# Where 128x128 transposes stand in an attention pipeline on one core

### What does this kernel compute?

```python
qh, kh, vh = split(q @ Wq.T), split(k @ Wk.T), split(v @ Wv.T)
scores = einsum('bhqd,bhkd->bhqk', qh, kh) / sqrt(16)
scores = where(mask_pad == 0, -1e20, scores)
scores = tril(scores)
scores = where(scores == 0, -1e20, scores)
out = einsum('bhqk,bhkd->bhqd', softmax(scores), vh)
out = out.transpose(0, 2, 1, 3).reshape(8, 256, 256) @ Wo.T + bo
return layer_norm(out + q, gamma, beta)
```

### What was edited?

Four transposes turn a batch's 256x256 `attn` into columns. Before, all four ran in a row behind the scores of an even step, into bank Bk, and ScalarE copied them out at once. Now, for batches 0 to 4 (even steps 4 to 12), the two of the first row tile run between the two parts of an even step's scores, into bank A, and ScalarE copies them out; the two of the second row tile run one in an even step and one in the following odd step, each ahead of `spread_max`, into bank Bk, and VectorE copies each out behind the bias. The check of the denominators (`check_den`) moves from the end of an odd step on VectorE to between `score_max` and `score_bias` of the next even step. The last two filled batches keep the four in a row.

```diff
@@ scores
                 late_keys(3).then_inc(s_late, 1)
+                if j == 0 and m < M - 2 and has(b - 2):
+                    columns_in_gap(b - 2)
                 after(pe, s_exp, 2 * m)
                 early_keys(2, slice(0, 1))
@@ TensorE
+            def columns_in_gap(b):
+                after(pe, s_yx, b)
+                pe.wait_ge(s_attn, b * T + 1)
+                for c in range(C):
+                    last = nc.tensor.transpose(A[:, c * P:(c + 1) * P], attn[:, 0, c * P:(c + 1) * P], ident[:, :])
+                last.then_inc(s_gap, 1)
+            def columns_ahead(b, j, m):
+                pe.wait_ge(s_oa, m)
+                pe.wait_ge(s_attn, (b + 1) * T)
+                nc.tensor.transpose(Bk[:, P:2 * P], attn[:, 1, j * P:(j + 1) * P], ident[:, :]).then_inc(s_cols, 1)
             def out_project(b, bank):
-                pe.wait_ge(s_aTc, b + 1)
+                pe.wait_ge(s_colsc, 2 * b + 1)
+                pe.wait_ge(s_gapc, b + 1)
                 for i in range(T):
                     for c in range(C):
+                        if i == T - 1 and c == C - 1:
+                            pe.wait_ge(s_colsc, 2 * b + 2)
@@ TensorE, the loop of steps
-                if j == 0 and has(b - 2):
-                    attn_to_columns(b - 2, Bk)
                 if j == 0 and b < L:
...
                     after(pe, s_yx, b - 2)
+                    after(pe, s_gapc, b - 1)
                     project_k(b + 1, A)
...
                 if m != 1 and m != 3:
+                    if has(b - 2):
+                        columns_ahead(b - 2, j, m)
                     spread_max(m)
@@ ScalarE
                 elif j == 0 and has(b - 2):
-                    take_attn(b - 2, Bk)
+                    act.wait_ge(s_gap, b - 1)
+                    after(act, s_y, (b - 2) * T)
+                    nc.scalar.copy(attnT[:, :, 0:P], A[:, 0:S].rearrange("p (c s) -> p c s", c=C)).then_inc(s_gapc, 1)
@@ VectorE
+            def take_columns(b, j):
+                dve.wait_ge(s_cols, 2 * b + j + 1)
+                after(dve, s_y, b * T)
+                nc.vector.tensor_copy(attnT[:, j, P:S], Bk[:, P:2 * P]).then_inc(s_colsc, 1)
...
                     aggregate(b - 3)
+                if j == 0 and has(b - 2):
+                    check_den(b - 2)
                 score_bias(m)
+                if has(b - 2):
+                    take_columns(b - 2, j)
...
                     divide(b - 1, j)
-                    if j == 1 and m < M - 3:
-                        check_den(b - 1)
```

More of the change, by code:

```diff
@@ L307, in cross_attention_layer_norm_kernel @@
             "s_s", "s_max", "s_zero", "s_tr", "s_bias", "s_exp", "s_tri", "s_pv", "s_o")
-        s_t, s_den, s_rden, s_attn, s_okd, s_aT, s_aTc = sems("s_t", "s_den", "s_rden", "s_attn", "s_okd", "s_aT", "s_aTc")
+        s_t, s_den, s_rden, s_attn, s_okd, s_aT, s_aTc, s_cols, s_colsc, s_gap, s_gapc = sems("s_t", "s_den", "s_rden", "s_attn", "s_okd", "s_aT", "s_aTc", "s_cols", "s_colsc", "s_gap", "s_gapc")
         s_xbo, s_y, s_yx, s_st, s_agg, s_var, s_rstd, s_shift, s_z0, s_z1, s_z = sems(
@@ L606, in attn_to_columns @@
             def attn_to_columns(b, bank):
+                pe.wait_ge(s_colsc, 2 * (L - 2))
                 pe.wait_ge(s_attn, (b + 1) * T)
@@ L690, in _ @@
                 elif j == 0:
-                    after(pe, s_aTc, b - 1)
+                    after(pe, s_attn, (b - 1) * T)
                     pe.wait_ge(s_bias, m)
@@ L726, in _ @@
                         pe.wait_ge(s_bias, m + 1)
+                        if has(b - 2):
+                            pe.wait_ge(s_colsc, 2 * (b - 2) + j + 1)
                         o_to_rows(b - 1, j, Bk)
@@ L735, in _ @@
             pv_late(2 * m - 2, O_ps[0])
-            pe.wait_ge(s_aTc, L - 1)
+            pe.wait_ge(s_aTc, 1)
             pv_early(2 * m - 1, O_ps[1])
@@ L756, in _ @@
             pv_late(2 * m - 2, O_ps[0])
-            pe.wait_ge(s_aTc, L)
+            pe.wait_ge(s_aTc, 2)
             pv_early(2 * m - 1, O_ps[1])
@@ L852, in take_attn @@
             def take_attn(b, bank):
-                act.wait_ge(s_aT, b + 1)
-                after(act, s_y, b * T)
+                act.wait_ge(s_aT, b - (L - 3))
+                act.wait_ge(s_y, b * T)
                 nc.scalar.copy(attnT[:, :, :], halves(bank)).then_inc(s_aTc, 1)
@@ L989, in last_divide @@
                 if k == 0:
-                    dve.wait_ge(s_aT, L)
+                    dve.wait_ge(s_aT, 2)
                 nc.vector.tensor_tensor(attn[:, :, k * P:(k + 1) * P].rearrange("p t (h d) -> p t h d", d=DH), rows[:, :, :, 0:DH],
@@ L1011, in divide @@
                 dve.wait_ge(s_rden, b * T + i + 1)
-                after(dve, s_aT, b)
+                if b == L - 1:
+                    dve.wait_ge(s_aT, 1)
+                elif b > 0:
+                    dve.wait_ge(s_cols, 2 * b - 1 + i)
                 nc.vector.tensor_tensor(attn[:, i, :].rearrange("p (h d) -> p h d", d=DH), o_rows(b, i)[:, :, 0:DH],
```

### What did one profiled run look like?

One profiled execution on the slowest core, in us unless ns is written; L12 is line 12 of the kernel. 1 busy time (PEld: TensorE's weight loads), 2 busy tenths in 40 slices (PEclk: granted clock), 3 DMA queues, 4 the chain that ended last, 5 costly groups with the idle time before them and its releaser, 6 DMA issues.

```text
span 157.2 us, 3329 instructions
## 1 busy us (share of the span) xinstructions
PE 144.4 (92%) x1249; PEld 95.4 (61%) x1249; DVE 122.4 (78%) x196; ACT 91.3 (58%) x123; POOL 86.1 (55%) x131
## 2 busy tenths in 40 slices
PE   7898999999999999999999999999999988889970
PEld 7676666666656566666666565666665646466430
DVE  6258777777985899678985898688967898998982
ACT  3217573766459373868279555958287746568420
POOL 5000509050815044873856674873577487895983
PEclk9999999999999999999999999999999999999998
DMA  5699000500042002401050005101010100010013
GB/s 161 183 285 253 25 0 0 178 26 0 0 144 62 0 2 65 139 0 67 6 200 4 32 34 156 44 4 67 20 48 4 67 4 0 0 69 0 4 67 136
DMA packets 8528, 10.05 MB, mean 64 GB/s; under 512 B 696, under 2 KB 6208, under 8 KB 8512
## 3 DMA queue, kind: packets, MB, share of 16 engines
q1 hardware_dynamic: 7968, 9.58, 19.3%
q10 hardware_dynamic: 544, 0.26, 0.6%
HBM read 7.74 MB, written 2.10 MB: 63 GB/s over the span
## 4 chain that ended last, share of the span: by engine, by line
PE 67%; DVE 18%; ACT 5%; POOL 4%; issue 3%; DVEq 0%; ACTq 0%; POOLq 0%
PE m_ps L516 18%; PE m_ps L590 9%; PE m_ps L534 9%; PE s_ps L544 7%; PE m_ps L618 6%; PE s_ps L550 4%; PE m_ps L597 4%; ACT o_sb L850 3%; DVE s_copy L940 3%; DVE y L1033 3%; DVE stats L1038 3%; PE m_ps L610 2%; PE s_ps L642 2%; DVE s_copy L949 2%; PE m_ps L603 2%
## 5 line engine op out<-in xcount | busy, mean ns | idle before, releaser
L399 POOL TENSOR_SCALAR_AFFINE_SELECT prob<-prob 128x512 f32<-128x512 f32 (+1 forms) x48 | 37.4, 806 | 52.3 <-ACT prob L843 52.3
L843 ACT ACTIVATE prob<-s_ps,bias 128x2048 f32<-128x2048 f32 (+1 forms) x32 | 47.6, 1537 | 5.5 <-DVE bias L955 5.5
L949 DVE TENSOR_SCALAR_CACHE_REDUCE s_copy<-s_ps 128x3072 bf16<-128x3072 f32 x13 | 43.6, 3352 | 7.5 <-PE s_ps L544 7.5
L544 PE MATMUL s_ps<-qz,kT_b 32*128 32x256 f32 (+1 forms) x192 | 31.8, 485 | 0.7 <-DVE kT_b L1058 0.6
L960 DVE TENSOR_TENSOR all_nonzero<-s_copy,all_nonzero 128x3072 bf16<-128x3072 bf16 x14 | 24.5, 1748 | 0.0
L550 PE MATMUL s_ps<-qz,kT_b 32*128 32x256 f32 x128 | 22.5, 426 | 0.1
L544 PEld LDWEIGHTS s_ps<-qz,kT_b 32*128 32x128 f32 x192 | 15.1, 183 | 11.7 <-ACT prob L843 7.7
L590 PE MATMUL m_ps<-prob,v 128*32 128x256 f32 x240 | 19.2, 391 | 0.0
L516 PE MATMUL m_ps<-xT_b,wq 128*128 128x256 f32 x64 | 16.8, 405 | 1.8 <-ACT o_sb L850 1.4
L534 PE MATMUL m_ps<-wv,cT_b 128*128 128x256 f32 x64 | 15.8, 390 | 0.0
L516 PE MATMUL m_ps<-cT_b,wk 128*128 128x256 f32 x64 | 15.6, 384 | 0.0
(11 more groups left out here) (115 smaller groups left out, 202.9 us busy)
## 6 DMA issues: line engine op xcount, KB each, us to landing
xT_b<-in_xT_dram SPq DMA_DIRECT2D x8, 256.0 KB, 3.1
cT_b<-in_cT_dram SPq DMA_DIRECT2D x8, 256.0 KB, 3.6
x_b<-in_x_dram SPq DMA_DIRECT2D x8, 256.0 KB, 3.1
out_dram<-z SPq DMA_DIRECT2D x6, 256.0 KB, 2.2
wv<-in_WvT_dram SPq DMA_DIRECT2D x1, 256.0 KB, 3.2
wo<-in_WoT_dram SPq DMA_DIRECT2D x1, 256.0 KB, 4.7
out_dram<-y SPq DMA_DIRECT2D x2, 128.0 KB, 1.7
out_dram<-z SPq DMA_DIRECT2D x2, 128.0 KB, 1.8
```

What stands on the lines that cost most here:

```text
L399: pool.affine_select(out=diag, in_=diag, compare_op=ALU.is_ge, fill=0.0, base=0, pattern=[[0, n] for n in free] + [[1, P]], channel_multip ...
L544: return nc.tensor.matmul(s_ps[:, EARLY_BANK[strip], at:at + (heads.stop - heads.start) * S], kT_b[p][rows, j, 0:P], qz[p][rows, j, heads, ...
L843: nc.scalar.activation(prob[m % 2][:, part], s_ps[:, :, :].rearrange("p a n -> p (a n)")[:, part], ACT.Exp, bias=bias[m % 2][:, :], scale= ...
L949: nc.vector.tensor_scalar(s_copy[m % 2][:, :], flat, SCALE, None, ALU.mult, ALU.max, accum_out=gmax_p[m % 2][:, :]).then_inc(s_max, 1)
```

### What were the times without the change?

| | before |
|---|---|
| median of three runs | 159.17 us (158.23 to 159.5) |
| profiled execution, its own time | 158.71 us |
| its span | 157.2 us |
| PE busy | 144.4 us (92%) |
| DVE busy | 122.4 us (78%) |
| ACT busy | 91.3 us (58%) |
| POOL busy | 86.1 us (55%) |
| granted TensorE clock, mean | 0.996 |

### Faster or slower?

The edit cost 0.51% of the run time.

The changed kernel takes 159.58 us (median of 20 runs, 158.9 to 160.4), the kernel before 158.88 us over 20 runs beside it (157.94 to 159.58). The ratio is 1.0051, with a 95% interval of 1.0033 to 1.0068: slower by half a per cent, about 0.8 us.

The account below looks back on a forecast made before the run. The loop from scores to next scores was taken to bound the kernel, limiting the gain to 5 x 0.35 = 1.75 us; keeping 0.1 per even step, five pairs gain 0.25 each, 1.2 in all: 158.0 us, range 157.0 to 159.5.

Parts of the forecast that it names:

- What bounds the steps: Loop of scores, maximum, spread, bias, exponential sets odd steps' 8.44 us; TensorE's four transposes make even steps 0.35 longer.
- The transposes taken from behind the scores: Behind the even step's scores: removing 0.49 us of transposes on TensorE takes the step from 8.79 towards 8.44 us.
- The two transposes in the gap: Between an even step's two score parts: about 0.24 us of transposes, some 0.13 hides, about 0.1 stays.
- One transpose ahead of each spread: On TensorE before each spread: 0.12 us, about fits the 0.15 us that the spread waits for the maximum anyway.
- The check of the denominators and the copies: On VectorE: the check goes into its wait for the spread, the copies behind the bias into idle time; no cost counted.
- The way to the other side: Spreads each 0.12 late, gap costs full 0.24: a pair of steps takes 0.13 us more, 159.8 us; no separate chance given.
- the likeliest outcome of the forecast: Whole kernel's time within 1% of the kernel before, given chance 0.65.

### Why was the prediction wrong?

The kernel was forecast to gain 1.2 us and to reach 158.0; it lost about 0.8 (ratio 1.0051, 1.0033 to 1.0068). The main cause is the pair of transposes between the two parts of the scores. They were costed at about 0.1 us per even step and cost 0.52: with them left out of the changed kernel an even step fell from 8.90 to 8.38 us and the kernel to 156.58 us, 0.9883 of the kernel before (0.9844 to 0.9923).

Point by point:

- **What bounds the steps.** Forecast: a loop of scores, maximum, spread, bias and exponential holds an odd step at 8.44 us, and in an even step TensorE's four transposes add 0.35. This held nearly: odd steps stayed at 8.43 to 8.45 in every kernel, and without the gap's transposes an even step came to 8.38, 0.41 less than before the change. But 0.08 of that was not the transposes' (see the check below).
- **The transposes taken from behind the scores.** Forecast: nearly all of the 0.35 us back in each even step. The lag of the spread behind the maximum fell from 0.46 to 0.14 us, a gain of 0.32. Right.
- **The two transposes in the gap.** Forecast: the first part's matmuls end near 92.27, the exponential they wait for at 92.40, so of 0.24 us some 0.13 hides and about 0.1 stays. This is the step that failed, twice over. First, the row taken as the end of the first part (three matmuls of L550, ending at 92.27) was not its last. The last two matmuls run on other strips of 32 rows and end some 1.13 us after the scores' start, 92.69 in those numbers, behind the exponential's end. There was no idle array in the gap, only a wait of the next loads, under which the strips were still at work. Second, the transposes could not have used the strips that were free, as an operation of another height than the strips' waited until all of them were through. With two operations on one strip of 32 rows in the same place an even step took 8.43 us; on 64 rows that were free, it took 9.17. Counted from the scores' start, the transposes' first weight load came at 1.06 us and the second part's at 1.43; with the gap empty the second part's came at 0.91. So the price is 0.15 us of waiting for the last strips (1.06 - 0.91) and 0.37 until the second part could load (1.43 - 1.06), and no part of it was hidden.
- **One transpose ahead of each spread.** Forecast: fits into the wait for the maximum. In the even step it did (lag 0.14 us). In the odd step it did not quite: the spread started 0.24 us behind the maximum's end instead of 0.15. The step kept 8.45 because the maximum started 1.24 us behind the exponential instead of 1.30; why it did was not tested. With these transposes put behind the scores again and the gap's left in place, both returned to 0.15 and 1.30, and an even step took 8.93 instead of 8.90. So the price of nothing came out, in the odd step by a gain that the forecast did not name.
- **The check of the denominators and the copies.** Forecast: into idle time, at no price. They cost nothing: the check ran at 99.00 to 99.16, and VectorE still waited 0.24 us for the spread. But the sum had no gain for the check, and there was one. Before, it stood on VectorE right ahead of the even step's maximum (93.54, the maximum at 93.72), which started 1.32 us behind the exponential. With the check moved and the gap's transposes left out, or put back behind the scores, the maximum started 1.24 behind it, 0.08 sooner.
- **The way to the other side.** It was named as a full 0.24 us in the gap plus late spreads, giving 159.8. The side was right, but the time came near by luck: the spreads cost nothing, and the gap cost twice what was allowed for it. That the kernel stayed within 1% of the one before, the likeliest outcome of the forecast, was not for its reason either: the gains were there, and the gap ate them.

So the sum of an even step is 8.79 - 0.32 - 0.08 + 0.52 = 8.91, measured 8.90. The five even steps lost 0.36, 0.16, 0.15, 0.11 and 0.12 us in the traces, 0.90 together; the first lost more, as its spread had only 0.21 to regain and its maximum came 0.58 later. With only the gap's two transposes put back behind the scores, where they hold TensorE for 0.27 us, an even step took 8.68 us and the kernel 158.39, level with the kernel before (0.9976 to 1.0018).

### What carries over to other kernels?

A gap in a timeline of strip matmuls is found from the last row of all strips, and by the weight loads, not from the row that looks last; here the array was still busy when the next part was let in. Work that is put between strips should have the strips' own height: two operations of 32 rows cost 0.05 us there, two transposes of 128 rows 0.52. The 32-row operations transposed only a quarter of each piece, though; no run did the whole work at that height. Behind the scores, ahead of a projection over the whole array, where the height changes anyway, the same two transposes held TensorE for 0.27 us, and the even step was 0.30 longer than with them left out (8.68 against 8.38).

### What did the runs show of the hardware that was not expected?

- TensorE did not start a 64-row operation on rows that were free while other strips of 32 rows worked: first load at 1.06 us after the scores' start, against 0.51 for 32 rows in the same place.
- A transpose and a plain matmul of the same float32 operands are not the same work. Two transposes showed as two loads with a median of 140 ns, two matmuls against the identity as four loads of 190 ns; with 16 columns instead of 128 the matmuls still cost more (even step 9.09 against 8.90).
- A wait can be named for an engine that had long been done: the load of the transposes in the gap is put down to VectorE's sum, which had ended 0.60 us earlier.
